# An audio tower on one core: the token-pair mean folded into the conv weights, one copy of x, and the head's vectors and weight halves made in another way

## The chip, the cores and the metric

The program runs on one core of one Trainium2 chip. Times are device microseconds of one execution. The kernel before took 1121.77 us as the median of three runs (1119.6 to 1124.04). The profile is of one execution with a span of 1124.6 us.

## The reference

`x` is (8, 750, 256). Each pair of neighbouring tokens becomes one token, so there are 8 batches of 375 tokens. The part that the change touches is the first function:

```
xb = hidden_states.reshape(B, L // 2, 2, D)
x = einsum('btki,oik->bto', xb, conv_w) + conv_b
x = x + xb.mean(axis=2)
mu = x.mean(-1);  var = mean(square(x - mu))
h = (x - mu) * rsqrt(var + 1e-5) * ln_gamma + ln_beta
```

Then come causal attention (16 heads of 64, W_qkv 256 x 3072, W_out 1024 x 256) on the layer norm of h, added to h, and a mixture of 8 experts (each 256 to 2 x 1024, gated by a sigmoid, back to 256) on another layer norm, with one expert per token chosen by a router, added again. Everything is float32.

## The kernel before

**Two phases.** Phase one takes the 8 batches one after the other: conv, two layer norms, q, k and v, the 16 heads, the output matrix, the router, and the sending of token rows to HBM sorted by expert. Phase two runs 31 slots of 128 sorted rows through the experts. A matmul of float32 precision is made of three cheaper ones (`mm3`, which shows as L1121 like every other matmul): each operand is held as a high half (`wq_hi`, rounded by a copy on ScalarE, ACT in the profile) and a low half (`wq_lo`, the difference, made on VectorE, DVE, or on GpSimd, POOL). Conv itself is plain float32: four matmuls of 256 columns for each of three units of 125 tokens.

**What sets the order.** Each engine runs its own written program; they meet through semaphores. `emit(b, rels)` is written once for each engine and lays down what belongs to one turn: the heads of batch `b`, the conv, norms and first q, k, v of batch `b + 1` (rel 1), and the end of batch `b - 1` (rel -1). The table `UNITS` says between which heads each small matmul unit stands. `phase_one` calls `emit(-1, (1,))`, which is the start, with no heads over it, then `emit(0)`, a loop over batches 1 to 6, and the last two turns. Three PSUM banks (`aux`) go round among the units, so the third conv unit waits (`free_bank`) until the first has been taken out. An engine that waits holds everything written behind the wait.

**The mean of a pair.** `x_in` holds a second copy of `x` with tokens on partitions. `sum_steps` (L331) adds the two tokens (L334) and twice the bias (L336) into `xsum`; `take` of a conv unit (L795) adds half of it to the matmul's result in PSUM and writes `u`. At the start VectorE runs `sum_steps`, after a broadcast load of `conv_b` and its doubling (L759); in every later turn GpSimd runs it first (L540), then the splits of expert weights (L534).

**The expert weights.** While the heads run, each batch also splits one expert: SP loads a chunk of 128 x 512, ACT rounds it (`raw_hi`), GpSimd takes the difference (`raw`, L534), SP stores both; 12 chunks for each batch.

**The start.** SP issues all loads in one row: `xT_in`, `wc`, `x_in`, the bias, two pieces of `wq_raw`, gamma and beta (both broadcast to 128 partitions), four pieces of `wq_raw`, the router's two, and `wo_raw`. ACT makes the six `wq_hi` and then `wo_hi` as they land. The low halves of q and k are made by VectorE (`low_halves`, L761) between its norm steps, those of v by GpSimd (`low_half_v`, L522), then `wo_lo` in one instruction (L562). GpSimd also computes the power -1/2 for each norm (`rstd`, L549 and L558). VectorE's normalising instruction is L830: `z` from `u`, then `n` from `h`.

## Time and profile before

| | |
|---|---|
| median of three runs | 1121.77 us (1119.6 to 1124.04) |
| span of the profiled execution | 1124.6 us; its own time beside the span is not given |
| TensorE busy, matmul | 1013.4 us (90%) |
| VectorE, ScalarE, GpSimd busy | 832.9, 551.6, 275.2 us |
| chain that ended last | PE 65%, DVE 17%, issue 7%, ACT 5%, DMA 3% |
| the split of a chunk, L534, 96 times | 125.6 us, mean 1308 ns |
| SP's loads of split expert weights, 16 times | 3072 KB each, about 10.5 us to landing |
| HBM read and written | 110.54 and 64.55 MB |

In the rows the engines are PE (TensorE matmul), PEld (its weight load), DVE, ACT, POOL, and SPq, ACTq, POOLq for what an engine issues. A name such as `aux<-wc,xT_in` says what is written and from what. Rows of the timeline have start, length, engine, line, operation; in brackets stands how long the engine was idle before and what ended it; x3 means three instructions merged, and the length then runs from the first's start to the last's end. Rows of one line have minimum, median and maximum length in ns, then the first and last start in us. A row of the windows has the window, its length, the busy time of PE, PEld, DVE, ACT and POOL with their counts, the granted clock, the DMA share and GB/s.

### The profile page before, as it was taken

The page shows a single profiled execution, that of the slowest core. Times are in us where ns is not written, and L with a number is a line of the kernel's source. Part 1 is how long each engine was busy: PE and PEld are TensorE (multiplying, and loading weights), DVE is VectorE, ACT ScalarE, POOL GpSimd, SP SyncE. Part 2 cuts the span into 40 slices and gives each one's busy share as a digit, 9 for nine tenths or more (in the row PEclk, how much of TensorE's full clock was granted, in tenths as well). Part 3 has the DMA queues.
Part 4 walks back from the last instruction along what each step waited for, and adds up shares of the span by engine and source line. Part 5 has one row for each costly group of instructions (what it writes and reads, how often), then busy time and mean ns, then how long its engine had stood idle before and what let it go on. Part 6 is the DMA issues. An engine that isn't in the chain of part 4 may idle for free.

```text
span 1124.6 us, 24696 instructions
## 1 busy us (share of the span) xinstructions
PE 1013.4 (90%) x6862; PEld 895.9 (80%) x6863; DVE 832.9 (74%) x2524; ACT 551.6 (49%) x1557; POOL 275.2 (24%) x227
## 2 busy tenths in 40 slices
PE   3399999989989989999998999997199999999996
PEld 2388898888889878888888889886178888888886
DVE  4779878878878987887887897874356666666664
ACT  2167556756665764765665576672022222222221
POOL 1524324143232332413314322211101111111111
PEclk7599999999999999999999999997599999999999
DMA  8145433434423523433343342446784757774110
GB/s 261 59 141 166 154 130 125 140 112 139 168 84 112 190 79 122 137 126 127 131 150 111 114 140 85 141 150 254 242 340 144 284 193 298 303 303 187 37 32 11
DMA packets 77909, 174.90 MB, mean 156 GB/s; under 512 B 11662, under 2 KB 34322, under 8 KB 74768
## 3 DMA queue, kind: packets, MB, share of 16 engines
q1 hardware_dynamic: 61488, 154.81, 39.1%
q0 software_dynamic: 7424, 11.15, 3.3%
q10 hardware_dynamic: 8928, 8.19, 2.5%
q8 instruction: 22, 0.36, 0.1%
q14 instruction: 47, 0.39, 0.1%
HBM read 110.54 MB, written 64.55 MB: 156 GB/s over the span
## 4 chain that ended last, share of the span: by engine, by line
PE 65%; DVE 17%; issue 7%; ACT 5%; DMA 3%; SPq 1%; POOL 0%; DVEq 0%; ACTq 0%; POOLq 0%
PE aux L1121 35%; PE sA L1121 10%; PE sB L1121 6%; PE pv L1261 6%; DVE probs L872 3%; DVE probs L883 3%; DVE qz_lo L780 3%; PE tA L1248 2%; ACT probs L634 2%; PE tB L1248 2%; DVE n L830 2%; DMA xs<-token_rows 1%; ACT qz_hi L598 1%; DMA bias<-in_conv_b 1%; PE tA L1335 1%
## 5 line engine op out<-in xcount | busy, mean ns | idle before, releaser
L634 ACT ACTIVATE probs<-probs,nmax 125x125 f32<-125x125 f32 (+2 forms) x384 | 189.0, 495 | 66.8 <-DVE nmax L872 66.2
L534 POOL TENSOR_TENSOR raw<-raw,raw_hi 128x512 fp32r<-128x512 f32 x96 | 125.6, 1308 | 223.3 <-ACT raw_hi L598 223.3
L883 DVE TENSOR_SCALAR probs<-probs,rinv 125x125 f32<-125x125 f32 (+2 forms) x384 | 153.5, 456 | 4.5
L692 ACT ACTIVATE sg<-gs 128x512 f32<-128x512 f32 x62 | 39.2, 632 | 199.0 <-DVE gs L1078 199.0
L872 DVE CUSTOM_DVE_ANT_0 probs<-sA,mask 125x125 f32<-125x125 f32 (+1 forms) x256 | 105.8, 413 | 24.8 <-issue 17.3
L1121 PE MATMUL aux<-nT_hi,wq_hi 128*128 128x376 f32 x256 | 93.6, 366 | 9.1 <-ACT n2T L598 4.7
L585 POOL DMA_INDIRECT out_rows<-yo,ids x31 | 30.2, 974 | 289.9 <-DVE yo L1096 289.9
L1261 PE MATMUL pv<-probsT,vv 125*64 125x375 f32 (+2 forms) x768 | 98.7, 392 | 1.9 <-ACT probsT L598 1.6
L1121 PE MATMUL sA<-kk_hi,qz_hi 128*125 128x130 f32 (+1 forms) x256 | 85.7, 335 | 14.7 <-DVE nmax L872 9.3
L1121 PE MATMUL aux<-ew,actT_hi 128*128 x496 | 95.7, 291 | 0.5 <-DVE ys L1090 0.5
L598 ACT ACTIVATE aT_hi<-pv 128x375 fp32r<-128x375 f32 x64 | 31.0, 484 | 132.1 <-PE pv L1261 132.1
L888 DVE COPY probsT<-tB 125x375 f32<-125x375 f32 x128 | 69.1, 540 | 26.2 <-PE tB L1248 25.7
L780 DVE TENSOR_TENSOR qz_lo<-aux,qz_hi 64x376 fp32r<-64x376 f32 x128 | 69.6, 544 | 24.0 <-ACT qz_hi L598 23.1
L1121 PE MATMUL aux<-nT_hi,wq_lo 128*128 128x376 f32 x256 | 86.6, 338 | 0.0
L1121 PE MATMUL aux<-nT_lo,wq_hi 128*128 128x376 f32 x256 | 86.4, 337 | 0.0
L1261 PEld LDWEIGHTS pv<-probsT,vv 125*64 125x64 f32 x768 | 51.2, 139 | 43.7 <-issue 24.2
L1121 PE MATMUL aux<-ew,xsT_hi 128*128 x248 | 78.3, 397 | 0.0
L1121 PE MATMUL sA<-kk_hi,qz_lo 128*125 128x130 f32 (+1 forms) x256 | 78.2, 305 | 0.0
L1121 PE MATMUL sA<-kk_lo,qz_hi 128*125 128x130 f32 (+1 forms) x256 | 78.0, 305 | 0.0
L1248 PE MATMUL tA<-ident,probs 125*125 125x125 f32 x384 | 68.1, 286 | 10.1 <-DVE probs L883 9.2
L1121 PEld LDWEIGHTS aux<-ew,actT_hi 128*128 128x128 f32 x496 | 75.6, 189 | 0.8 <-issue 0.7
L598 ACT ACTIVATE qz_hi<-aux 64x376 fp32r<-64x376 f32 x128 | 61.0, 476 | 31.1 <-PE aux L1121 30.4
(201 smaller groups left out, 2864.6 us busy)
## 6 DMA issues: line engine op xcount, KB each, us to landing
raw<-in_w SPq DMA_DIRECT2D x96, 256.0 KB, 3.3
expert_w_hi<-raw_hi SPq DMA_DIRECT2D x96, 256.0 KB, 2.0
expert_w_lo<-raw SPq DMA_DIRECT2D x96, 256.0 KB, 2.4
ew<-expert_w_hi SPq DMA_DIRECT2D x8, 3072.0 KB, 10.6
ew<-expert_w_lo SPq DMA_DIRECT2D x8, 3072.0 KB, 10.3
ew<-in_b SPq DMA_DIRECT2D x8, 1024.0 KB, 4.7
xT_in<-in_xT SPq DMA_DIRECT2D x8, 750.0 KB, 4.8
x_in<-in_x SPq DMA_DIRECT2D x8, 750.0 KB
```

What stands on the lines that cost most here:

```text
L534: pool.tensor_tensor(raw[:, i, :].bitcast(F32R), raw[:, i, :], raw_hi[:, i, :].bitcast(F32), ALU.subtract).then_inc(chunk_lo_made, 1)
L585: pool.indirect_dma_start(out, bass.IndirectOffsetOnAxis(ids[:, par:par + 1], 0), yo[:, par, :], None, bounds_check=T - 1, oob_is_err=Fals ...
L598: return nc.scalar.activation(dst, src, ACT.Copy)
L634: last = nc.scalar.activation(s, s, ACT.Exp, bias=nmax[:, h % 4, t:t + 1], scale=-1.0, accum_out=rsum[:, h % 4, t:t + 1])
L692: nc.scalar.activation(sg[:, j, :], gs[:, j, :], ACT.Sigmoid).then_inc(gated, 1)
L780: last = V.tensor_tensor(qz_lo[half, index % 2, a, :], src[half, 0:LP], qz_hi[half, index % 2, a, :].bitcast(F32), ALU.subtract)
L872: V.tensor_tensor_reduce(out=probs[:, h % 4, o:o + n], in0=bk[0:TP, bo:bo + n], in1=mask[0:TP, L - n:L], scale=-HD ** -0.5, scalar=3e38, o ...
L883: last = V.tensor_scalar(s, s, rinv[:, h % 4, t:t + 1], None, ALU.mult)
L888: V.tensor_copy(probsT[:, h % 2, L:2 * L], tB[0:TP, 0:L]).then_inc(probsT_dve, 1)
L1121: return nc.tensor.matmul(o, l, r, start=start, stop=stop)
L1248: last = nc.tensor.transpose(bk[0:TP, o:o + TP], probs[:, h % 4, c:c + TP], ident[0:TP, 0:TP])
L1261: last = nc.tensor.matmul(pv[a * HD:(a + 1) * HD, first:L], vv[:, p // 2 % 2, j, c:c + HD], probsT[:, a, o:o + n], start=(j == 0), stop=(j ...
```

## The change

- The mean of a pair is the same as a matmul with half an identity, so 0.5 is added to the diagonals of the four conv weight blocks (four VectorE instructions at the start, after `wc` has landed and `ident` is made). `x_in`, `xsum` and `sum_steps` go, and the second copy of `x` is no longer loaded. Taking a conv unit becomes one addition of the bias.
- `conv_b`, `gamma`, `beta` and `router_b` are loaded into one partition (`vec`) by four DMAs on ACT's queue, with `router_w` behind them. Two float32 matmuls with a row of ones spread them over the partitions into the PSUM banks `pv` and `tA`, ahead of conv on TensorE; ACT copies them out in four instructions ahead of its `wq_hi`.
- The low halves of q go to GpSimd and stand ahead of its first `rstd`; those of k and v to VectorE, one after the first statistics, one after `n`, two after `nT_lo`. `wo_lo` is made in eight instructions, after `n` is done.
- Some tiles change places in SBUF (`probsT`, `wo_hi`, `wo_lo`).

```
-            engine.tensor_tensor(xsum[:, :, :], x_in[:, :, 0:D], x_in[:, :, D:], ALU.add).then_inc(xsum_step, 1)
...
-                sp.dma_start(x_in[:, :, :], src.rearrange("t p d -> p t d")).then_inc(x_landed, 16)
-            sp.dma_start(bias2[:, :], conv_b.partition_broadcast(128)).then_inc(bias_landed, 16)
...
+            def low_half_q(c):
+                cols = slice(0, H * HD)
+                pool.wait_ge(w_hi_made, 1 + c)
+                pool.tensor_tensor(wq_lo[:, c, cols], wq_raw[:, c, cols], wq_hi[:, c, cols].bitcast(F32),
+                                   ALU.subtract).then_inc(w_lo_q_made, 1)
...
-                if 1 in rels and not first:
-                    pool.wait_ge(conv_taken, nth(b, NT, NT - 1))
-                    sum_steps(pool, b + 1)
+                if first:
+                    low_half_q(0)
+                    low_half_q(1)
...
+                    pool.wait_ge(normed, 2)
                     pool.wait_ge(wo_halved, 1)
-                    pool.tensor_tensor(wo_lo[:, :, :], wo_raw[:, :, :], wo_hi[:, :, :].bitcast(F32),
-                                       ALU.subtract).then_inc(wo_halved, 1)
+                    for c in range(NP):
+                        last = pool.tensor_tensor(wo_lo[:, c, :], wo_raw[:, c, :], wo_hi[:, c, :].bitcast(F32),
+                                                  ALU.subtract)
+                    last.then_inc(wo_halved, 1)
...
+            for k, src in enumerate((conv_b, gamma, beta)):
+                ac.dma_start(vec[0:1, k * D:(k + 1) * D], src.unsqueeze(0)).then_inc(vec_landed, 16)
+            ac.dma_start(vec[0:1, 3 * D:], router_b.unsqueeze(0)).then_inc(vec_landed, 16)
+            ac.dma_start(rw[:, :, :], router_w.rearrange("(c p) e -> p c e", p=128)).then_inc(router_landed, 16)
+            ac.wait_ge(vec_spread, 1)
+            copy(bias[:, :], pv[:, 0:D])
...
+            ve.wait_ge(wc_landed, 16)
+            for c in range(4):
+                o = c % 2 * 128
+                last = V.scalar_tensor_tensor(out=wc[:, c, o:o + 128], in0=ident[:, :], scalar=0.5,
+                                              in1=wc[:, c, o:o + 128], op0=ALU.mult, op1=ALU.add)
+            last.then_inc(wc_made, 1)
...
-                    V.scalar_tensor_tensor(out=u[:, index, :], in0=xsum[:, index, :], scalar=0.5,
-                                           in1=src[0:TP, 0:D], op0=ALU.mult, op1=ALU.add).then_inc(conv_taken, 1)
+                    V.tensor_tensor(u[:, index, :], src[0:TP, 0:D], bias[0:TP, :], ALU.add).then_inc(conv_taken, 1)
...
+            pe.wait_ge(ones_made, 1)
+            pe.wait_ge(vec_landed, 64)
+            mm(pv[:, 0:2 * D], ones_row[0:1, :], vec[0:1, 0:2 * D], True, True)
+            mm(tA[:, 0:D + E], ones_row[0:1, :], vec[0:1, 2 * D:], True, True).then_inc(vec_spread, 1)
             phase_one(pe, emit)
```

GpSimd's program at the start, up to the first chunk splits, before:

```order
L549 TENSOR_TENSOR rstd<-veps,halfs 125x3 [waits veps_made]
L526 TENSOR_TENSOR wq_lo<-wq_raw,wq_hi 128x1024 [waits w_hi_made]
L558 TENSOR_TENSOR rstd<-veps,halfs 125x3 [waits veps_made]
L526 TENSOR_TENSOR wq_lo<-wq_raw,wq_hi 128x1024 [waits w_hi_made]
L562 TENSOR_TENSOR wo_lo<-wo_raw,wo_hi 128x2048 [waits wo_halved]
L334 TENSOR_TENSOR xsum<-x_in 125x768 [waits x_landed,conv_taken]
L336 TENSOR_TENSOR xsum<-xsum,bias_77 125x768 [waits xsum_step]
```

and the same place now:

```order
L509 TENSOR_TENSOR wq_lo<-wq_raw,wq_hi 128x1024 [waits w_hi_made] x2
L532 TENSOR_TENSOR rstd<-veps,halfs 125x3 [waits veps_made]
L539 TENSOR_TENSOR rstd<-veps,halfs 125x3 [waits veps_made]
L544 TENSOR_TENSOR wo_lo<-wo_raw,wo_hi 128x256 [waits wo_halved,normed]
L544 TENSOR_TENSOR wo_lo<-wo_raw,wo_hi 128x256 x7
```

Two `wq_lo` stand ahead of the first `rstd` instead of behind each, `wo_lo` is in eight pieces with a wait for `normed`, and the sums are gone, here and at the top of the loop over the batches.

VectorE's program from the second norm's statistics (`veps` of `h`) to the first q unit, before:

```order
L826 TENSOR_SCALAR veps<-mv 125x3 [waits aggr_made1]
L767 TENSOR_TENSOR wq_lo<-wq_raw,wq_hi 128x1024 [waits w_hi_made]
L830 TENSOR_SCALAR n_62<-h_75,mv,rstd 125x256 [waits rstd_made]
L830 TENSOR_SCALAR n_62<-h_75,mv,rstd 125x256 x2
L767 TENSOR_TENSOR wq_lo<-wq_raw,wq_hi 128x1024 [waits w_hi_made]
L790 TENSOR_TENSOR nT_lo<-aux,nT_hi 128x2x125 [waits nT_hi_taken,pe_nT] x3
L767 TENSOR_TENSOR wq_lo<-wq_raw,wq_hi 128x1024 [waits w_hi_made]
L780 TENSOR_TENSOR qz_lo<-aux,qz_hi 64x376 [waits q_hi_taken,pe_q,router_landed]
```

and now:

```order
L822 TENSOR_SCALAR veps<-mv 125x3 [waits aggr_made1]
L826 TENSOR_SCALAR n_60<-h_73,mv,rstd 125x256 [waits rstd_made]
L826 TENSOR_SCALAR n_60<-h_73,mv,rstd 125x256 x2
L765 TENSOR_TENSOR wq_lo<-wq_raw,wq_hi 128x1024 [waits w_hi_made]
L788 TENSOR_TENSOR nT_lo<-aux,nT_hi 128x2x125 [waits nT_hi_taken,pe_nT] x3
L765 TENSOR_TENSOR wq_lo<-wq_raw,wq_hi 128x1024 [waits w_hi_made] x2
L778 TENSOR_TENSOR qz_lo<-aux,qz_hi 64x376 [waits q_hi_taken,pe_q]
```

The `wq_lo` between `veps` and `n` is gone, and two stand behind `nT_lo` instead of one.

TensorE's first rows now (before, conv's stood first and waited for `wc_landed`):

```order
L1112 MATMUL pv<-vec,ones_row 128x512 [waits vec_landed,ones_made]
L1112 MATMUL tA<-vec,ones_row 128x264
L1112 MATMUL aux<-wc,xT_in 125x256 [waits wc_made,xT_landed]
L1112 MATMUL aux<-wc,xT_in 125x256 x3
L1112 MATMUL aux<-wc,xT_in 125x256 [waits wc_made,xT_landed]
L1112 MATMUL aux<-wc,xT_in 125x256 x3
L1112 MATMUL aux<-wc,xT_in 125x256 [waits wc_made,xT_landed,conv_taken]
```

The two spreading matmuls stand ahead of conv, so conv waits for the vectors too.

## Rows read from the trace of the kernel before

**Rows 1.** Chain of waits, start to 48 us: start us, length us, what
```profile
2.62 14.03 DMA bias<-in_conv_b
19.61 3.79 PE aux L1121 x8
23.42 0.43 DVE u L795
25.05 1.80 POOL rstd L549
26.88 3.09 DVE z L830 x3
35.67 8.75 DVE n L830 x3
44.50 0.66 PE aux L1205 x2
```

**Rows 2.** Instructions by time at the start; then two lines' own rows
```profile
19.24 1.06 ACT L598 ACTIVATE wq_hi<-wq_raw 128x1024 fp32r<-128x1024 f32 x1 [0.23 <-DMA wq_raw<-in_w_qkv]
26.83 2.34 POOL L526 TENSOR_TENSOR wq_lo<-wq_raw,wq_hi 128x1024 fp32r<-128x1024 f32 x1
37.90 4.54 POOL L562 TENSOR_TENSOR wo_lo<-wo_raw,wo_hi 128x2048 fp32r<-128x2048 f32 x1
51.22 1.11 DVE L780 TENSOR_TENSOR qz_lo<-aux,qz_hi 64x376 fp32r<-64x376 f32 x2 [2.32 <-ACT qz_hi L598]
...
L830 DVE TENSOR_SCALAR n<-h,mv,rstd x24: 401/404/4581, 35.7 to 663.1; 125x256 f32 x18, 125x256 f32<-125x256 f32 x6
...
L549 POOL TENSOR_TENSOR rstd<-veps,halfs x8: 849/849/1794, 25.1 to 634.7; 125x3 f32<-125x3 f32 x8
```

**Rows 3.** Busy us of the engines in one batch's window
```profile
317.00:408.00 91.00, 86.44 (x631) 77.24 (x628) 75.43 (x258) 57.40 (x174) 29.38 (x22) 1.00 0.40 130
```

**Rows 4.** Conv's matmul records in two windows; then the window 7 to 15
```profile
L1121 PE MATMUL aux<-wc,xT_in x5: 631/631/631, 7.6 to 9.3; 128*125 128x256 f32 x5
L1121 PE MATMUL aux<-wc,xT_in x6: 379/380/607, 11.4 to 12.7; 128*125 128x256 f32 x6
...
7.00:15.00 8.00, 6.08 (x16) 4.55 (x16) 0.00 (x0) 0.00 (x0) 0.00 (x0) 1.00 1.04 231
```

**Rows 5.** ACT-queue loads in the chain; conv's begin, taking `u`
```profile
810.77 2.14 DMA xs<-token_rows
824.78 13.93 DMA xs<-token_rows
...
7.02 6.08 PE L1121 MATMUL aux<-wc,xT_in 128*125 128x256 f32 x16 [7.02 <-DMA wc<-in_conv_w]
...
L795 DVE SCALAR_TENSOR_TENSOR u<-xsum,aux x24: 402/420/422, 19.1 to 632.4; 125x256 f32<-125x256 f32 x24
```

**Rows 6.** A batch head by time; sixth pair of sums; L334; L883 total
```profile
230.21 0.62 ACT L598 ACTIVATE raw_hi<-raw 128x512 fp32r<-128x512 f32 x1
230.38 3.09 DVE L883 TENSOR_SCALAR probs<-probs,rinv 125x125 f32<-125x125 f32 x3
233.22 1.37 POOL L534 TENSOR_TENSOR raw<-raw,raw_hi 128x512 fp32r<-128x512 f32 x1
233.52 0.59 PE L1248 MATMUL tA<-ident,probs 125*125 125x125 f32 x3 [1.04 <-DVE probs L883]
235.12 0.45 PE L1121 MATMUL aux<-nT_hi,wq_hi 128*128 128x376 f32 x1 [0.68 <-DVE kk_lo L785]
...
125.58 0.59 PE L1248 MATMUL tA<-ident,probs 125*125 125x125 f32 x3 [1.54 <-DVE probs L883]
...
134.59 0.87 DVE L883 TENSOR_SCALAR probs<-probs,rinv 125x125 f32<-125x125 f32 x3
...
L334 POOL TENSOR_TENSOR xsum<-x_in x7: 1832/1849/1872, 42.4 to 598.9; 125x768 f32<-125x768 f32 x7
...
sum 725.00, DVE 153.46; mean DVE 19.18
```

More of the change, by code:

```diff
@@ L77, in event, with tower @@
     return index[0] * NT + index[1] if kind == "v" else index
-def tower(nc, xT, x, conv_w, conv_b, gamma, beta, w_qkv, w_out, router_w, router_b,
+def tower(nc, xT, conv_w, conv_b, gamma, beta, w_qkv, w_out, router_w, router_b,
           w1, b1, w2, b2, out):
@@ L121, in tower @@
         xT_in = sb("xT_in", [128, 4, L])
-        x_in = sb("x_in", [TP, NT, 2 * D])
+        wc = sb("wc", [128, 4, D])
         x_end = cursor[0]
-        wc = sb("wc", [128, 4, D])
-        xsum = sb("xsum", [TP, NT, D])
         u = sb("u", [TP, NT, D])
@@ L137, in tower @@
         probs = sb("probs", [TP, 4, 2 * L])
+        probsT = sb("probsT", [TP, 2, 2 * L])
         attention_end = cursor[0]
-        probsT = sb("probsT", [TP, 2, 2 * L])
+        wo_hi = sb("wo_hi", [128, NP, D], F32R)
+        wo_lo = sb("wo_lo", [128, NP, D], F32R)
+        wout_end = cursor[0]
         n2T_start = cursor[0]
         n2T = sb("n2T", [128, 2, L])
-        wo_hi = sb("wo_hi", [128, NP, D], F32R)
-        wo_lo = sb("wo_lo", [128, NP, D], F32R)
         h1 = sb("h1", [TP, 2 * NT * D])
         rw = sb("rw", [128, 2, E])
-        bias2 = sb("bias2", [128, D])
+        bias = sb("bias", [128, D])
+        vec = sb("vec", [1, 3 * D + E])
+        ones_row = sb("ones_row", [1, 128])
         gam = sb("gam", [128, D])
@@ L185, in tower @@
         attn_start = cursor[0]
-        assert x_end - phase_start >= BLOCK * 4 and attention_end - phase_start >= 2 * BLOCK * 4
+        assert x_end - phase_start >= BLOCK * 4
+        assert attention_end - phase_start >= (BLOCK + WCOLS) * 4 and wout_end - phase_start >= 2 * BLOCK * 4
         aT_hi = sb("aT_hi", [128, NP, L], F32R)
@@ L363, in load_x @@
                 src_T = xT[:, :, 0:L] if first else xT[:, :, bass.ds(b * L, L)]
-                src = x[0] if first else x[bass.ds(b, 1)].rearrange("a t p d -> (a t) p d")
                 sp.dma_start(xT_in[:, :, :], src_T).then_inc(xT_landed, 16)
@@ L552, in emit @@
                     scale_shift(pool, b + 1)
-                if first:
-                    low_half_v(0)
                 split(b, (7, 8), rels)
@@ L598, in copy @@
                 return nc.scalar.activation(dst, src, ACT.Copy)
+            for k, src in enumerate((conv_b, gamma, beta)):
[4 more added lines that the diff above has]
+            copy(bias[:, :], pv[:, 0:D])
+            copy(gam[:, :], pv[:, D:2 * D])
+            copy(bet[:, :], tA[:, 0:D])
+            copy(rb[:, :], tA[:, D:D + E]).then_inc(vec_made, 1)
             for i in range(3):
@@ L925, in emit @@
                         if 0 not in rels:
-                            low_halves(range(2, 3))
+                            low_halves(range(3, 4))
                     for un in units_of(places[2], rels):
@@ L944, in emit @@
                         if 0 not in rels:
-                            low_halves(range(1))
+                            low_halves(range(2, 3))
                     if p == 5 and -1 in rels:
@@ L954, in emit @@
                         norm_stats(1, b + 1, stats_made, nth(b + 1, 2 * NT, 2 * NT - 1), veps_made)
-                        if 0 not in rels:
-                            low_halves(range(1, 2))
                     if p == 7 and -1 in rels:
@@ L1371, in _ @@
             phase_two(pe, slot)
-INS = ["xT", "x", "conv_w", "conv_b", "gamma", "beta", "w_qkv", "w_out", "router_w", "router_b",
+INS = ["xT", "conv_w", "conv_b", "gamma", "beta", "w_qkv", "w_out", "router_w", "router_b",
        "w1", "b1", "w2", "b2"]
```

47 lines of the change are left out of this document (12 added, 35 removed).

## The prediction

> **What bounds the kernel now.** I read the chain of waits first, then the instructions in order of time, then the windows. The chain names the resource of each stretch. From 0 to 48 us TensorE does almost nothing: the chain goes through the broadcast load of `conv_b` (issued at 2.62, landed 14.03 us later), the doubling of the bias, the two sums into `xsum`, the third conv unit, GpSimd's power for `rstd`, and two sets of three normalising instructions that take 3.09 and 8.75 us [rows 1]. Three such instructions undisturbed should take about 1.2 us, since the median of one is 0.404 us [rows 2]. From 53 us on the span is TensorE's: 86.4 us busy of the 91 of a batch [rows 3]. What is left there to gain is where TensorE waits at the head of a batch, and the only part of the change that reaches the batches is the removal of GpSimd's two sums [rows 6]. The second half of the program (31 expert slots, 840 to 1124 us) is untouched, and I cost it at nothing.
>
> **Why an instruction of VectorE grows.** In the first normalising set VectorE runs beside GpSimd's `wq_lo` (26.83 to 29.17); the second begins at 35.67 beside another `wq_lo`, runs beside all of `wo_lo` (37.90 to 42.44) and the first `xsum` (1.85 more), and ends at 44.4 [rows 1, 2, 6]. It ends when the third of GpSimd's instructions does: each of its own three was held for a whole one of GpSimd's. The Trainium skill, "SBUF — State Buffer", section "SBUF: two separate sides", says that VectorE and GpSimd share a port pair, taken whole by whichever starts first; the trace agrees here (8.75 us against 1.2).
>
> **Start, part by part.** The path of the new start is: vectors land, two spreading matmuls, conv, statistics, normalise.
> - Vectors: five small issues on ACT's queue. For an issue I allow 0.5, an allowance without a row that lies inside the bounds below: from 0.8 us on, the fourth is out at 2.8. The nearest rows for landing are two 128 KB loads on ACT's queue: 2.14 us on a quiet chip and 13.93 while SP's 3 MB loads run [rows 5]. A 1 KB vector has one row to move where these have 128, so I take 2.14 plus 1: landed at 5.9. Bounds: 4.9 and 16.7.
> - Spreading matmuls: 776 columns in fp32. Conv's 256-column matmul is two records 0.43 apart, so 0.85 us cold [rows 4]; 776/256 × 0.85 = 2.6. They end at 8.5.
> - Fold: four VectorE instructions 128 wide after `wc` landed (conv's first matmul, which waited for it, begins at 7.02). A 256-wide one takes 0.42 [rows 5], so 0.22 each, 0.9: ready at 7.9. The matmuls, not the fold, release conv at 8.5: 1.5 later than before.
> - Conv: before, the third unit waited for the first to be taken, which waited for `xsum`, so TensorE stood from 13.1 (7.02 + 6.08) to 19.6 and ran the third unit, four matmuls, in 3.79 us, the low level of its clock [rows 1, 5]. Now the first unit is taken as soon as it and ACT's four copies are done (8.6 + 4 × 0.4 = 10.2), and nothing interrupts TensorE. The records of the first two units came 0.43 us apart up to 9.3 and half that in the second window [rows 4], so there the clock had risen from its low level (1.2 GHz) to its high one (2.4) while TensorE worked, though the column of the granted clock has 1.00 for the whole of 7 to 15. All low, the twelve matmuls end at 8.5 + 12 × 0.85 + 0.1 = 18.8; all high at 13.7. I take 14.5, because the rise came inside the first two units before, and the spreading matmuls now run ahead of them. So the third `u` begins at 14.5 instead of 23.42.
> - First `rstd`: 1.63 us from there as before (23.42 to 25.05), so wanted at 16.1. GpSimd now first makes both q halves, 2.34 each, from ACT's `wq_hi` copies. Before, the second of these copies began at 19.24 [rows 2], with 0.75 MB of `x` and 128 KB of `conv_b` ahead of its data. At the 231 GB/s of 7 to 15 us [rows 4] these are 3.9 us; the halves would be done at 19.24 + 1.06 - 3.9 + 2.34 = 18.7. If the data never lag, ACT's copies after 10.2 set the pace: 10.2 + 1.06 + 2 × 2.34 = 15.9. I take 17.0. What is queued behind them on GpSimd is just this `rstd`, and VectorE waits for it.
> - The power takes 0.85 alone [rows 2] but 1.80 in the start, since VectorE's `wq_lo` was begun just ahead. That stays at the first `rstd` (z at 18.9) and goes at the second: -0.9.
> - z: 3.09 becomes 1.24 (-1.85), ending at 20.1. From there to n were 5.7 us (29.97 to 35.67), now 0.9 less, 4.8: n begins at 24.9 and takes 1.24 instead of 8.75 (-7.5). First transpose at about 26.2, not 44.50: 18.3 us earlier.
> - Given back: `wo_lo` is now eight pieces of 4.54/8 = 0.57 us after n. VectorE makes three `wq_lo` of 1.22 in that stretch. Two of them, before one, stand between nT_lo and the first qz_lo, where VectorE was idle for 2.32 us [rows 2]: one more takes 1.22 of it, two collisions of 0.57 the rest, and one ahead of nT_lo may shift that. I charge 0.3. Start: **-18.0**, bounds -14 (slow halves, low clock) and -21.
>
> A rule speaks against the pieces: the same section of the Trainium skill counts a VectorE instruction with two SBUF inputs, as `wq_lo` is, among those that a GpSimd one which reads SBUF holds. By the rule the charge would be 0.6, without it zero.
>
> **Batches.** GpSimd's two sums, 1.85 and 1.96 us, run seven times, and six of them among the heads [rows 6]. At five batch heads the three divides take 2.87 to 3.09 us against 0.87 free (one row of the five stands here); TensorE then stands 1.04 us for them and 0.68 for kk_lo behind them. For the sixth pair of sums, at 121 us, TensorE stands 1.54 us [rows 6]. Take the sums away and GpSimd's own chunk split is next: ACT's raw_hi copy ends at 230.83, the third divide would begin about 230.9. If the split is first, the divide ends 1.37 later and the gain is 0.9; if the divide is first, both idles go: 1.7. I take 1.3 × 5 = 6.5, plus 1.5 for the sixth: **-8**. Bounds: -2 (every divide meets the split fully and only the sixth gains) and -10 (1.7 × 5 + 1.5: all this idle goes). Of `u`, one 0.42 instruction replaces another. The `x` loads, 0.75 MB each, are hidden by the batch before, whose work covers them: the 5 us that one takes has 90 us of TensorE's work over it [rows 3].
>
> **Sum.** -18 - 8 = -26. The page gives the profiled execution's span, 1124.6, and no other time of it: the span would be 1098.6. It lies 2.8 above the median of the runs, 1121.77; against that median 1095.8, say 1096.
>
> **Rivals.**
> 1. The split takes the sums' place: at each batch head the divide is held as before. For: ACT's copy ends within 0.1 us of the divide. Against: one GpSimd instruction instead of two, 1.37 instead of 3.8. -18 - 2 = -20: 1102.
> 2. The vectors are late, kept back by SP's big loads as the 13.93 us load was. Conv starts as much later: (16.7 - 5.9) = 10.8; the clock then matters less. -26 + 10.8: 1107. For: SP now issues all of `wq` right behind `wc`, on shared DMA engines. Against: one row, not 128. The Trainium skill, "DMA: Bandwidth & Descriptors", section "Issuing engines are not separate DMA queues", says that loads of different issuers run on the same 16 engines and interleave. That is this rival's rule; the 13.93 us row agrees with it, the 2.14 row shows only that a quiet chip is quick.
> 3. Slower: new collisions. The 96 chunk splits keep their place behind ACT's copies, but all phases shift. Now the divides' total is 153.5 us [rows 6] against 128 × 0.87 = 111.4; 5 × 2.1 + 1.5 of the excess are the sums', so some 30 belong to splits and z, h. If splits newly hold a divide for 1 us each on TensorE's path, 26 new hits out of 96 cancel the gain; at 40 the time is 1096 + 40 = 1136. Against: each split follows a copy that stands at a fixed place among the heads.
> 4. TensorE's clock stays low through conv and the q halves are slow: -14 - 8: 1100.
>
> **Chances.** Forecast 0.50 (own range 1090 to 1100), rival 1 0.13, rival 4 0.17, rival 2 0.11, no net effect for some unseen reason 0.04, rival 3 0.05. The range of 8 in 10 goes from 1089 (both outer bounds, -31, is 1091, and the runs before spread by 2 each way) to 1109 (it holds rival 2). What a measurement of this kernel tells from no change is about 0.5%, 5.6 us: faster 0.91, same 0.04, slower 0.05.
>
> **What would show it.** After: the first transpose of n at 24 to 31 us; u's third instruction near 14.5 (18.9 if the clock stayed low); z and n sets of 1.2 us; first `rstd` waiting for veps (my 16.1) or for GpSimd's q halves; the vectors' matmul at 5 to 7 (rival 2: over 12). In the batches divides at the head of about 1 or 2 us, period 92 becoming 90.5. If the first transpose comes after 36 us, or the batches keep their period, the forecast is wrong.

## The result and the profile after

The changed kernel takes 1080.53 us (median of four runs, 1080.4 to 1085.54) against 1120.68 us (four runs, 1116.8 to 1124.04): a ratio of 0.9652, 95% interval 0.9624 to 0.968. It is 40 us faster, where 26 were forecast, and lies 8.5 us below the range. The profiled execution took 1080.5 us with a span of 1078.7. The lines of its page that answer to the table of before:

```profile
span 1078.7 us, 24641 instructions
PE 1003.8 (93%) x6866; PEld 890.0 (83%) x6867; DVE 811.9 (75%) x2526; ACT 551.2 (51%) x1561; POOL 250.4 (23%) x220
PEclk8899999999999999999999999995699999999998
q14 instruction: 22, 0.18, 0.1%
PE 73%; DVE 13%; issue 6%; ACT 4%; SPq 1%; DMA 1%; ACTq 0%; DVEq 0%; POOLq 0%; POOL 0%
```

TensorE's share rose from 90% to 93%. The fourth line counts packets of instructions: the profile calls queue 14 one of instructions, and in the experiments below its count changes with VectorE's program alone, so I read it as VectorE's fetching of its own code. Before it read:

```profile
q14 instruction: 47, 0.39, 0.1%
```

There are 25 packets fewer, each of 8192 bytes. They take no bandwidth to speak of, and I had passed over the line.

**The start.** The chain of waits of the new kernel (start, length, what), to set beside [rows 1]:

```profile
2.12 4.24 DMA vec<-in_router_b
6.36 0.14 issue
6.49 2.04 PE pv L1112 x2
8.53 0.88 PE tA L1112 x2
9.41 7.98 PE aux L1112 x24
17.41 0.44 DVE u L792
17.85 9.98 issue
27.83 0.66 PE aux L1196 x2
```

The timeline fills the 9.98 us that the chain calls "issue":

```profile
11.47 4.68 POOL L509 TENSOR_TENSOR wq_lo<-wq_raw,wq_hi 128x1024 fp32r<-128x1024 f32 x2 [8.55 <-ACT wq_hi L581]
19.05 1.80 POOL L532 TENSOR_TENSOR rstd<-veps,halfs 125x3 f32<-125x3 f32 x1 [2.89 <-DVE veps L822]
20.88 1.06 DVE L826 TENSOR_SCALAR z<-u,mv,rstd 125x256 f32<-125x256 f32 x3 [0.78 <-POOL rstd L532]
26.67 1.06 DVE L826 TENSOR_SCALAR n<-h,mv,rstd 125x256 f32<-125x256 f32 x3 [0.97 <-POOL rstd L539]
27.81 8.43 POOL L544 TENSOR_TENSOR wo_lo<-wo_raw,wo_hi 128x256 fp32r<-128x256 f32 x8 [1.18 <-DVE n L826]
```

The first transpose of `n` begins at 27.83 instead of 44.50: 16.7 us earlier. The scores begin as much earlier (53.82 to 37.11), so nothing of it was given back. Of the 16.7, 6.0 lie ahead of the third `u` (23.42 to 17.41) and 10.7 behind it.

**The batches.** What TensorE waited for from 200 to 600 us before (in total, times, longest):

```profile
PE sA L1121 <- DVE nmax L872: 7.0, 5, 1.5
PE tA L1248 <- DVE probs L883: 4.0, 6, 1.0
PE aux L1121 <- ACT n2T L598: 3.1, 4, 0.8
PE aux L1121 <- DVE kk_lo L785: 2.7, 4, 0.7
```

and after:

```profile
PE aux L1112 <- ACT n2T L581: 3.1, 4, 0.8
PE sA L1112 <- DVE kk_lo L783: 1.5, 4, 0.4
PE aux L1112 <- DVE qz_lo L778: 0.9, 5, 0.2
PE tA L1239 <- DVE probs L879: 0.5, 3, 0.2
```

The second and fourth lines of before are those that I priced. The first and largest, 1.4 us a turn, I had not priced, and it is gone too. It comes from here, VectorE's first instruction after its loop's turn, before and after (the bracket is its idle time ahead of it):

```profile
411.93 0.29 DVE L872 CUSTOM_DVE_ANT_0 probs<-sA,mask 125x125 f32<-125x125 f32 x1 [3.10 <-issue]
```

```profile
380.07 0.29 DVE L868 CUSTOM_DVE_ANT_0 probs<-sA,mask 125x125 f32<-125x125 f32 x1 [0.59 <-issue]
```

"<-issue" means that no semaphore held it; I call this idle time VectorE's stop. The one shown of before runs from 408.83 to 411.93, and the trace has a packet of queue 14 beginning about 1 us into it, as into those of the other four turns. In the turn from 409.81 to 501.39 the view of the DMA queues has

```profile
q14 instruction: 5, 0.04, 0.1%
```

and in the turn of after, from 380.45 to 468.39, no line of queue 14 at all. One whole turn of the loop, from the first row sent to HBM to that of the next turn (window, length, busy PE, PEld, DVE, ACT, POOL, clock, DMA share, GB/s), before:

```profile
409.81:501.39 91.58, 87.03 (x636) 77.68 (x634) 76.05 (x261) 57.39 (x174) 29.33 (x22) 1.00 0.39 129
```

and after:

```profile
380.45:468.39 87.94, 86.34 (x635) 77.49 (x633) 74.22 (x262) 57.21 (x174) 25.44 (x21) 1.00 0.39 125
```

A turn is 3.64 us shorter: 2.95 less idle time of TensorE (4.55 to 1.60) and 0.69 less in its matmuls' records, of which there are as many.

**Where the 45.9 us between the two spans lie:** 16.7 in the start; 3.7 from there to the loop, of them about 1.7 a stretch of TensorE's low clock level (1.2 GHz) at 128 us; 18.2 in five turns; 3.3 in two more such stretches, at 295 and 572 us, inside the loop; 0.4 up to the end of the batches; 3.6 after them. That last stretch takes 325 to 330 us in all the traces of this study, whatever was changed, so its share is none of the change's. The profiled execution of before was also slower than all four timed ones; the medians are 40.2 apart. Such a stretch shows in the clock column of a window of before:

```profile
293.00:298.00 5.00, 4.62 (x26) 3.43 (x27) 4.79 (x15) 2.19 (x7) 1.52 (x2) 0.72 1.01 343
```

### The profile page after: what moved, and what is told of

Same layout as the page of the kernel before. It is cut to its first block, busy times and chain, and to the rows that moved or that the text cites. A ratio compares the mean times of both kernels' runs of the same rounds, so it can differ in the third digit from the quotient of the medians.

```text
span 1078.7 us, 24641 instructions
## 1 busy us (share of the span) xinstructions
PE 1003.8 (93%) x6866; PEld 890.0 (83%) x6867; DVE 811.9 (75%) x2526; ACT 551.2 (51%) x1561; POOL 250.4 (23%) x220
## 4 chain that ended last, share of the span: by engine, by line
PE 73%; DVE 13%; issue 6%; ACT 4%; SPq 1%; DMA 1%; ACTq 0%; DVEq 0%; POOLq 0%; POOL 0%
PE aux L1112 40%; PE sA L1112 11%; PE sB L1112 7%; PE pv L1252 6%; DVE probs L868 3%; PE tA L1239 3%; DVE probs L879 3%; PE tB L1239 2%; ACT probs L626 2%; DVE qz_lo L778 2%; PE tA L1330 1%; PE tB L1330 1%; ACT qz_hi L581 1%; DVE n L826 1%; ACT probsT L581 1%
## 5 line engine op out<-in xcount | busy, mean ns | idle before, releaser
L879 DVE TENSOR_SCALAR probs<-probs,rinv 125x125 f32<-125x125 f32 (+2 forms) x384 | 140.3, 426 | 4.5
L626 ACT ACTIVATION_READ_ACCUMULATOR probs<-probs,nmax 125x1 f32 x384 | 72.4, 188 | 0.0
```

The lines of the kernel that those rows point to most:

```text
L626: last = nc.scalar.activation(s, s, ACT.Exp, bias=nmax[:, h % 4, t:t + 1], scale=-1.0, accum_out=rsum[:, h % 4, t:t + 1])
L879: last = V.tensor_scalar(s, s, rinv[:, h % 4, t:t + 1], None, ALU.mult)
```

## The experiments

Two questions: what a turn of the loop gained, and what the start did. Theory 1: in the loop, the sums and VectorE's long stop together give all of it. Rival: something else of the change does (tiles moved, the new `u`, no `x_in` load), or the stop is an effect of the sums. Theory 2, of the start: the bias was late because `x` lay ahead of it in the queue; its rival: because a broadcast to 128 partitions is slow. Each ratio is against runs of the kernel before that were made beside it: their medians were 1120.14 (experiments 1, 2, 3, 7), 1119.9 (4, 6, 8, 9) and 1121.32 (5, 10 and the first two kernels of 11); beside the last three kernels of 11 there was a single run, 1116.67. Each time below stands against 1080.53 from another group of runs, so a difference of a few us between two kernels is less certain than its own interval.

**1. VectorE's code moved by eight instructions.**

```
+            for _ in range(8):
+                ve.sem_inc(waits_passed, 1)
             ve.wait_ge(pool_const, N_CONST)
             ve.wait_ge(vec_made, 1)
             phase_one(ve, emit)
```

> The changed kernel with 8 semaphore increments that nobody waits for added to VectorE's program ahead of the loop over the batches; nothing in the loop is changed. Code theory: in the kernel before, VectorE fetched its loop's instructions anew in every turn (instruction queue q14: 47 packets against 22 after) and stood 3.1 us at each turn against 0.6 after; whether it does depends on how many instructions it has and where the loop begins, not on the sums. Then 8 instructions more bring the fetches back: q14 above 40 packets, about 3.1 us idle at each of five turns, batch period up from 87.95 by 1.5 to 2.5 us, time up by 8 to 14 us to 1089 to 1095. Port theory (all the gain in the batches comes from the sums on GpSimd no longer holding VectorE's divides): 8 cheap instructions at the start do nothing, q14 stays near 22, time 1080 to 1082.

Measured: 1091.2 us (1089.69 to 1093.16), 0.9731 [0.969, 0.9772]. 47 packets, a stop of 3.1, and a turn of 89.44. VectorE's loop now begins 347 instructions into its program, where it began at 339 (its place, below). The increments are over before anything waits for VectorE (first transpose 27.44). So 10.7 us of the change's gain hang on where VectorE's loop begins, and the kernel with the long stop lies 29 us under before, near the forecast and inside its range.

```profile
q14 instruction: 47, 0.39, 0.1%
PE sA L1114 <- DVE nmax L868: 7.2, 5, 1.7
387.64:477.08 89.44, 86.47 (x636) 77.50 (x634) 74.15 (x261) 57.31 (x174) 25.58 (x20) 1.00 0.39 123
```

**2. The same with 112.**

> The changed kernel with 112 such semaphore increments on VectorE at the same place, where it waits for conv. It tells the position of the loop from the mere count of added instructions. Code theory with a position that repeats with the 8 KB of one fetch (128 instructions of 64 bytes, so 112 more is like 16 fewer): no fetches in the loop, q14 near 22 to 24, turn idle 0.6, time 1080 to 1083 plus at most 2 us if the increments reach beyond VectorE's wait. If the count decides and not the position: fetches as with 8, 1089 to 1096. Port theory: 1080 to 1083.

Measured: 1089.2 us (1087.62 to 1091.74), 0.9725 [0.9682, 0.9768]: 22 packets, stop 0.6, turns of 87.9. This many increments outlast the wait that they stand beside, so the start is 5.7 us later (first transpose 33.50). Of the rest of the 8.7 us the profiled execution has 2.7 in the stretch behind the batches, where nothing was changed. In the loop it is the kernel after again: it isn't the number of instructions ahead, but their place.

**3. The 112 in the kernel before.**

> The kernel before with 112 such semaphore increments on VectorE ahead of its wait for the broadcast conv_b, where it is idle for 10.6 us. Nothing else is changed, the sums on GpSimd stay. Code theory: the loop moves to a place where it is not fetched anew, q14 falls from 47 to about 25, the turn idle from 3.1 to 0.6, the period from 91.6 to 89 to 90, and the time from 1120.7 to 1106 to 1112; the rest of the period to 87.95 is the sums' part. Port theory: no change, 1119 to 1122.

Measured: 1128.88 us (1126.04 to 1130.06), 1.0076 [1.0053, 1.0099]: 0.76% slower, though the stop went from 3.1 to 0.6 and the packets from 47 to 22. (Of the 8.7 us, 1.2 are the increments' at the start: first transpose 45.68.) The divides took the wait over. Without the stop they begin early enough to run beside both of GpSimd's sums, where in before they took 2.87 to 3.09 [rows 6]:

```profile
PE tA L1250 <- DVE probs L885: 10.4, 5, 2.6
319.91 4.61 DVE L885 TENSOR_SCALAR probs<-probs,rinv 125x125 f32<-125x125 f32 x3
320.44 1.85 POOL L334 TENSOR_TENSOR xsum<-x_in 125x768 f32<-125x768 f32 x1
322.37 1.93 POOL L336 TENSOR_TENSOR xsum<-xsum,bias 125x768 f32<-125x768 f32 x1
324.57 0.59 PE L1250 MATMUL tA<-ident,probs 125*125 125x125 f32 x3 [2.54 <-DVE probs L885]
410.67:503.76 93.09, 88.28 (x636) 78.98 (x634) 77.91 (x262) 57.43 (x174) 29.24 (x23) 0.98 0.39 126
```

The wait for `nmax` is gone, that for the divides grew from 4.0 to 10.4, and within 2.3 us behind each the granted clock falls to its low level for 3.4 us, once 6.8 (mean of the turn 0.98). My expectation of a gain failed: with the sums present, the stop cost nothing.

**4. The kernel before without the sums.**

```
-                    sum_steps(pool, b + 1)
+                    pool.wait_ge(x_landed, nth(b + 1, 1, 0) * 16)
+                    pool.sem_inc(xsum_step, 1)
+                    pool.sem_inc(xsum_step, 1)
```

> The kernel before without GpSimd's two sums in the turns after the start (GpSimd waits for x_in as before and increments xsum_step twice); batches 1 to 7 then take their pair mean from batch 0. VectorE's program is untouched, so it still fetches its loop anew (q14 47 packets). It isolates the sums. From the changed kernel with 8 increments more, whose period was 89.45 with fetches and no sums, I expect a period of 89.4 to 89.6 against 91.6, three divides of 0.87 at the batch head, and the time 13 to 17 us under the kernel before (1104 to 1107). If the sums' part is only TensorE's own idle that the prediction counted (1.3 a turn): period 90.3, time 1111 to 1113.

Measured: 1108.63 us (1104.51 to 1109.63), 0.9896 [0.9859, 0.9933]. The kernel leaves the sums of batch 1 out too, and the first of these ran beside `n` in the start; so `n` is shorter and the first transpose comes at 43.30, 1.2 earlier than before. The fetches and the stop stay:

```profile
35.95 7.25 DVE L832 TENSOR_SCALAR n<-h,mv,rstd 125x256 f32<-125x256 f32 x3 [0.75 <-POOL rstd L560]
PE sA L1123 <- DVE nmax L874: 7.2, 5, 1.7
399.50:488.96 89.46, 86.49 (x636) 77.51 (x634) 74.05 (x261) 57.27 (x174) 25.60 (x21) 1.00 0.41 132
```

A turn is 2.12 us shorter: 1.58 of idle time (4.55 to 2.97) and 0.54 of records. My 1.3, and even my bound of 1.7, counted idle time alone.

**5. Both: no sums, and 112 increments.**

> The kernel before with GpSimd's two sums of every later batch left out (the pair mean of batches 1 to 7 is then taken from batch 0), and with 112 increments ahead of VectorE's first wait. It completes a square: before (sums, long stop) has a period of 91.6; sums gone, long stop 89.46; sums, short stop 93.1 with a low clock in every turn. Theory one, the two causes together are the whole of what the loop gained: period 87.95 as in the kernel after, and against the kernel with only the sums gone (1108.6) 6 x 1.5 = 9 us less, plus up to 5 back for the increments at the start: 1099 to 1105. Theory two, something else of the change (tiles moved in SBUF, the u instruction, no x_in load) gives part of the 3.65 us of a turn: the period stays at 88.5 or more.

Measured: 1098.91 us (1098.1 to 1100.41), 0.9809 [0.9781, 0.9836], 22 packets.

```profile
398.26:486.23 87.97, 86.36 (x636) 77.48 (x634) 74.21 (x262) 57.20 (x174) 25.39 (x20) 1.00 0.41 134
```

That is the turn of the kernel after, to 0.03 us: no other part of the change shows in it. The square of turns is 91.58 (both), 93.09 (stop gone, with the low clock), 89.46 (sums gone), 87.97 (neither). The two don't add: the stop's removal is worth 1.5 only once the sums are gone, and the sums are worth 2.1 with the stop present and 5.1 without it. Where I give each a share, it is in the order sums first.

**6. The weight halves in their old order, in the kernel after.**

```
                 if first:
-                    low_half_q(0)
-                    low_half_q(1)
...
+                    low_half_q(0)        # v's, behind the first rstd
...
+                    low_half_q(1)        # v's, behind the second
...
-                        low_halves(range(4, 6))
+                        low_halves(range(3, 4))
```

> The changed kernel with the old order of the weight halves: q and k on VectorE between its norm steps, v on GpSimd behind each rstd; wo_lo stays in eight pieces behind n. Theory, the port pair: z meets the first v half (up about 1.9 us or until it ends), the second rstd meets a q half (up 0.9), n meets the second v half (up 1.3 to 2.3). First transpose at 31.5 to 33 instead of 27.8, time up 4 to 5 us. If only the split of wo_lo counts: first transpose within 1 us of 27.8. VectorE's instruction count is unchanged, so q14 stays near 22.

Measured: 1087.91 us (1081.89 to 1090.67), 0.9724 [0.9686, 0.9761]. The first transpose comes 3.9 later, as expected, the median 7.4, more than expected; the profiled execution took 1081.9, the other four 1087 to 1091, and what they had on top isn't shown. Its `z` and `n` again run beside a `wq_lo` of GpSimd:

```profile
19.80 3.08 DVE L826 TENSOR_SCALAR z<-u,mv,rstd 125x256 f32<-125x256 f32 x3 [0.79 <-POOL rstd L529]
28.52 3.07 DVE L826 TENSOR_SCALAR n<-h,mv,rstd 125x256 f32<-125x256 f32 x3 [0.75 <-POOL rstd L538]
31.68 1.07 PE L1198 MATMUL aux<-ident,n 125*128 125x125 f32 x4 [15.39 <-issue]
```

From third `u` to first transpose are 15.3 us here, 10.4 in the kernel after and 21.1 in before. The new order of the halves gives 4.9; the other 5.7 are the difference between `n` at 3.07 here and 8.75 with `wo_lo` and a sum beside it [rows 1].

**7. `wo_lo` in one instruction, without its wait for `n`.**

```
-                    pool.wait_ge(normed, 2)
...
+                    pool.tensor_tensor(wo_lo[:, :, :], wo_raw[:, :, :], wo_hi[:, :, :].bitcast(F32),
+                                       ALU.subtract).then_inc(wo_halved, 1)
```

> The changed kernel with wo_lo made by one GpSimd instruction and without its wait for n, as before the change. If GpSimd holds VectorE's normalising instructions for whole instructions of its own: wo_lo starts right behind the second rstd, the second of the three n instructions ends with it, the n set takes 4.5 to 5.5 us instead of 1.06, the first transpose moves from 27.8 to about 31.5 to 32.5, time up by 3 to 4.5 us. If splitting wo_lo gave nothing (n would be short anyway, since the q and v halves are out of its way): within 0.5 us of the changed kernel.

Measured: 1090.31 us (1084.04 to 1093.17), 0.9709 [0.9659, 0.9759].

```profile
26.12 4.49 POOL L542 TENSOR_TENSOR wo_lo<-wo_raw,wo_hi 128x2048 fp32r<-128x2048 f32 x1
26.19 5.22 DVE L823 TENSOR_SCALAR n<-h,mv,rstd 125x256 f32<-125x256 f32 x3 [0.97 <-POOL rstd L539]
```

GpSimd was 0.07 us ahead, and `n` takes 5.22 instead of 1.06. The first transpose comes at 31.52, 3.7 later. The time rose by 9.8, more than the 3 to 4.5 expected: the profiled execution has three stretches of low clock in the batches, where the kernel after has none, and the stretch behind the batches is 3.5 longer.

**8. The vectors by broadcast loads on SP in their old places, but with no `x_in` load ahead of them; no spreading matmuls and no copies of them.**

```
+            sp.dma_start(bias[:, :], conv_b.partition_broadcast(128)).then_inc(vec_landed, 16)
...
-            mm(pv[:, 0:2 * D], ones_row[0:1, :], vec[0:1, 0:2 * D], True, True)
-            mm(tA[:, 0:D + E], ones_row[0:1, :], vec[0:1, 2 * D:], True, True).then_inc(vec_spread, 1)
```

> The changed kernel with conv_b, gamma, beta and router_b loaded by broadcast DMAs on SP's queue in their old places, straight into their tiles; the spreading matmuls, ACT's four copies and the four one-partition loads are left out. Theory 1, the vectors' new way is what brought the start forward: the broadcast bias still lands late (12 to 15 us), the first u waits for it, the third conv unit after it, and TensorE's clock falls in between; first transpose at 30 to 33 instead of 27.8, time up 3 to 6 us. Theory 2, the bias was late before only because x lay ahead of it: it lands at 8 to 9, conv starts at 7.9 instead of 9.4, and the start is 1 to 1.5 us earlier. VectorE has one instruction more ahead of its loop (340); if that brings the fetches back, q14 shows 47 packets and the time has 8 to 10 us on top, which I then take off by the trace.

Measured: 1079.86 us (1077.3 to 1083.86), 0.9648 [0.961, 0.9687], the same as the kernel after.

```profile
8.42 6.91 PE L1111 MATMUL aux<-wc,xT_in 128*125 128x256 f32 x24 [8.42 <-DVE wc L752]
15.36 0.42 DVE L789 TENSOR_TENSOR u<-aux,bias 125x256 f32<-125x256 f32 x1 [0.84 <-PE aux L1111]
```

The bias, behind `xT_in` and `wc` as before but without the 0.75 MB of `x_in` between, landed 6.9 us after its issue, against 14.03 before [rows 1], and conv waited only for the fold: theory 2 holds, and the spreading by matmuls gained nothing. That it is the place in the queue, and not the bytes in flight, isn't shown: in before `gam`, issued 2.7 us behind the bias on the same queue, landed 2.2 us ahead of it.

**9. The bias alone spread ahead of conv, k's half behind `n`, `wo_lo` behind four of VectorE's.**

```
-            mm(pv[:, 0:2 * D], ones_row[0:1, :], vec[0:1, 0:2 * D], True, True)
...
+            mm(pv[:, 0:D], ones_row[0:1, :], vec[0:1, 0:D], True, True).then_inc(vec_spread, 1)
...
+                if kind == "conv" and index == NT - 1 and isinstance(b, int) and b < 0:
+                    mm(tB[:, 0:2 * D], ones_row[0:1, :], vec[0:1, D:3 * D], True, True)
```

> The changed kernel with three more edits of the start. Only the bias is spread ahead of conv; gamma, beta and router_b are spread behind the third unit (TensorE then idles anyway). The k half that stood beside the first rstd moves behind n, and wo_lo waits for the four halves of VectorE. Expected by parts: conv begins when wc is folded, 7.9 to 8.0 instead of 9.4 (-1.4); the first rstd takes 0.86 instead of 1.80 (-0.9); nT_lo and qz_lo no longer meet wo_lo pieces (-0.4). First transpose at 25.3 to 26, time 1077.5 to 1078.5 against 1080.5. If GpSimd's q halves then hold the first rstd (they end at 16.15 in the changed kernel, from ACT's copies, which now start earlier), part of the 1.4 is lost. If the 340th instruction of VectorE brings the fetches back, 8 to 10 us more and q14 at 47.

Measured: 1079.13 us (1077.88 to 1082.97), 0.9632 [0.9602, 0.9662]. The first transpose comes at 25.79, 2.0 earlier than after, and its loop begins at place 340, with 22 packets; the median is 1.4 us lower, above the 1077.5 to 1078.5 expected, and the ranges of the runs overlap.

**10. Experiment 8 with the order of 9.**

```
-                        low_halves(range(4, 6))
+                        low_halves(range(3, 6))
...
-                    pool.wait_ge(normed, 2)
+                    pool.wait_ge(w_lo_made, 4)
```

> The kernel after with its vectors broadcast to 128 partitions by DMAs on SP's queue (bias ahead of x), no spreading matmuls and no copies of them, the low half of k moved behind n, and wo_lo waiting for one more of VectorE's halves. If the two parts add: first transpose of n at 24.9 (25.84 with the broadcast alone, 27.83 in the kernel after), 22 packets of instructions, period 87.95, and 1078 us against 1080.5. If VectorE's order gives nothing: 1079.9 as with the broadcast alone. If the changed place of VectorE's loop brings the fetches back, 47 packets, a stop of 3.1 and 1088 to 1090.

Measured: 1079.74 us (1079.12 to 1084.54), 0.9646 [0.9618, 0.9673]. The first transpose came at 26.42, not 24.9, since its conv ran longer at the low clock (8.39 us against 6.91). The parts don't add, and 8, 9 and 10 are all the same as the kernel after by this measurement. I have no version that beats it.

**11. Where the stop comes from.** Five more places of VectorE's loop, by 4, 96, 103, 108 and 141 increments at the place of experiment 1, each of one run.

> The kernel after, with four increments of an unused count on VectorE ahead of its first instructions, beside its wait for the constants. VectorE's loop over the batches keeps its instructions but begins four places later in its program (343 ahead of it; 339 in the kernel after, 347 in the one with eight, where fetches and the long stop came back; 343 in the kernel before, which has them). Theory of position: whether VectorE's loop is fetched again each turn depends only on where it begins; so here, at 343, it is: about 47 packets on the instruction queue, a stop of VectorE at the loop's turn of about 3.1 us, period of a batch 89.4, and 1088 to 1092 us. Theory of length: the loop's own length (360 instructions here, 362 before) decides, and the kernel with eight was an accident of something else: 22 packets, stop of 0.6, period 87.9, 1080 us.

> As the last, but with 96 increments, sixteen fewer than in the kernel that had the short stop with 112 (435 instructions ahead of the loop against 451). Theory of position, with code fetched in blocks of 8192 bytes, 64 bytes for each instruction (both sizes are my reading of the packets): the loop's 360 instructions span three blocks or four by where it begins, modulo 128 places: 339 and 451 are 83 and 67, 343 and 347 are 87 and 91, and 435 is 51. If what counts is an end of the loop in one block more, the bound lies between 83 and 87, and 51 lies on the quick side: 22 packets, a stop of 0.6 and a period of 87.9, with the start 4 to 5 us later than after. Theory of a narrow window: only some starts are quick, and 51 is not among them: 47 packets, a stop of 3.1, a period of 89.4.

> The kernel after with 108 increments on VectorE ahead of its wait for the constants: its loop now begins at place 447. Quick starts so far: 339, 340, 451, 455; slow ones: 343, 347, 435. Theory A, blocks of 128 instructions (8192 bytes, the packets' size, at 64 bytes for one): a loop of 360 fits three blocks from 25 starts out of 128, and those that hold the known ones run from about 60 to 86 modulo 128; 447 is 63: quick. Theory B, blocks of 256 (16 KiB, two of them held: the Trainium skill's figure, "Runtime: NRT & Kernel Launch", section "Instruction fetch mechanics"): the loop fits two blocks from 153 starts out of 256, from about 190 to 342: quick too. Quick means 22 packets of instructions, a period of 87.9 and a stop of 0.6. Theory C, the starts are no window at all but a thing of single places: anything.

> As the last, with 103 increments: place 442, which is 58 modulo 128 and 186 modulo 256. By theories A and B both it lies just outside the window whose other end lies between 340 and 343: slow, 47 packets, and a period of 89.4 or more. If it is quick, the window is wider than the arithmetic of either allows.

> As the last, with 141 increments: place 480, which is 96 modulo 128 and 224 modulo 256. Theory A (blocks of 128, window 60 to 86): slow, 47 packets and a period of 89.4 or more. Theory B (blocks of 256, window 190 to 342): quick, 22 packets, a stop of 0.6 and a period of 87.9. The time says nothing here, since the increments make the start some 8 us later.

| kernel | loop begins at | modulo 128 | q14 packets | stops of VectorE, us | turn, us | time, us |
|---|---|---|---|---|---|---|
| after with 96 increments | 435 | 51 | 47 | 3.1 + 1.0 | 91.2 | 1103.99 |
| with 103 | 442 | 58 | 47 | 3.1 + 1.9 | 93 to 96 | 1117.19 |
| with 108 | 447 | 63 | 22 | 0.6 | 87.9 | 1086.24 |
| with 112 (experiment 2) | 451 | 67 | 22 | 0.6 | 87.9 | 1089.2 |
| before with 112 (experiment 3); without sums (5) | 455 | 71 | 22 | 0.6 | 93.1; 88.0 | 1128.88; 1098.91 |
| after; experiment 8 | 339; 340 | 83; 84 | 22 | 0.6 | 87.9 | 1080.53; 1079.86 |
| before; without sums (4) | 343 | 87 | 47 | 3.1 | 91.6; 89.5 | 1120.68; 1108.63 |
| after with 4 increments | 343 | 87 | 47 | 4.1 | 92.1 | 1100.69 |
| with 8 (experiment 1) | 347 | 91 | 47 | 3.1 | 89.4 | 1091.2 |
| with 141 | 480 | 96 | 48 | 3.1 | 89.4 | 1095.86 |

The place is the number of VectorE's instructions ahead of its loop, which the traces show; the loop has 360 of them, in before and the kernels made from it 362. A packet's 8192 bytes I take as 128 instructions of 64 bytes. (The turns are without a stretch of low clock where there is one such; with 4 and with 103 increments, and in experiment 3, every turn has one. The second stops are those of the last three turns; in the first two they are 3.5 with 96 increments and 4.2 to 4.4 with 103.) The row that costs most, 103 increments, shows what a stop does to TensorE, and the second stop behind the first:

```profile
PE sA L1114 <- DVE nmax L868: 22.4, 5, 6.0
496.33 0.29 DVE L868 CUSTOM_DVE_ANT_0 probs<-sA,mask 125x125 f32<-125x125 f32 x1 [3.37 <-issue]
498.49 0.08 DVE L868 DVE_READ_ACCUMULATOR2_ANT nmax<- 125x1 f32 x1 [1.87 <-issue]
```

Five instructions further, with 108, the same code takes 31 us less. With 4 increments the fetches came as the theory of position has them, but not the rest: a stop of 4.1 and a turn of 92.1, not 3.1 and 89.4, and 8.7 us above the expected range. My reading of 435 as a quick place failed; its rival, a narrow window, held. For the last three the expectations of theory A came true: the loop of 360 instructions is kept if it lies in three blocks of 128, which leaves 25 starts of 128, and the block's border falls between 60 and 62. With 108 and 103 theory B expected the same; 480 alone tells them apart, by one run, and speaks for A. At 343 the loop of after ends one to three instructions beyond a border, and its stop is longer; at 442 it begins two to four ahead of one, at 435 nine to eleven, and both have a second stop, the latter a shorter one. The Trainium skill, "Runtime: NRT & Kernel Launch", section "Instruction fetch mechanics", says that a taken branch to a page that is no longer held forces a fetch before the engine goes on. The stop of 3.1 us with a packet inside it agrees with that. The section's figures are 32 KiB of instruction memory, held as two blocks of 16 KiB; the packets here have 8192 bytes, and place 480, which two blocks of 16 KiB would hold, is slow. An account that fits all rows is four blocks of 8192, the fourth fetched ahead while the third runs: a loop over three blocks then stays whole, and one over four is fetched anew (five packets a turn were measured, 25 in five turns). That the fourth is fetched ahead is argued, not shown, and so is the reason for a fifth packet.

## Why the prediction was wrong

**The start came nearly as forecast; the batches' term was too small, and a second cause stood in no term.** The sum was -18 for the start and -8 for the batches, with bounds -2 and -10. Measured: -16.7 and, between start and end of the batches, -20.6, with 5.0 more from clock stretches.

- **The step that failed is the batches' term, 1.3 × 5 = 6.5 and 1.5 for the sixth pair, in two ways.** First, one turn's sums were worth 2.12 (experiment 4), not 1.3 and not at most 1.7: I added up TensorE's waits beside the divides and `kk_lo`, where its idle time fell by 1.58, and left out that its matmuls' records shrink as well, by 0.54 a turn. For 1.5 at the sixth pair some 2.0 came. Second, 1.5 us a turn came from the stop of VectorE at its loop's turn, when its code is fetched again (experiments 1, 5 and 11); the sum put it at nothing, since I hadn't seen it. The change took four instructions from ahead of the loop and two out of it, and so moved its start from place 343 to 339, past the border of the window. Nothing in the change aims at that: this part of the gain is luck, and with the loop at 347 the same work takes 1091.2 (experiment 1), in the forecast's range. In medians: sums -11.3 (experiment 4), of which 1.2 belong to the start; the stop -11.4 (from there to experiment 5, -9.7, plus the 1.7 that the increments cost its start); the start by the traces -16.7. With the 1.2 counted once these are -38.2 of the -40.2. The two medians of the stop are from different groups of runs; against the runs of before beside each, -9.7 becomes -11.1, so the ledger is good to 1 or 2 us.
- **What the profile offered.** [rows 3] have 4.56 us of TensorE idle in a turn; my terms named 1.7 of it, and I didn't ask for the rest. The waits of the first view above name 1.4 of the rest in one line.
- **The stretches of low clock** I had in no term. Before has three in the batches, after none, for some 1.7 us each. In every turn with a wait of TensorE of 2.4 us and more (experiment 3, and 4 and 103 increments of 11) one comes during it or within 2.3 us behind it. Shorter waits don't tell: experiment 4 has five waits of 1.4 to 1.7 and no such stretch in its batches, while those of before at 295 and 572 and the three of experiment 7 follow a wait of 0.4 for `kk_lo`. Where they fall there isn't settled, so I can't say that the change removed the three of before. The mean granted clock of single executions goes with their times: in the kernel after 0.970 and 0.971 at 1080.4 to 1080.6, and 0.966 at 1085.5.
- **Vectors** landed at 6.36 against 5.9 forecast, spreads ended at 9.4 against 8.5: rival 2 fell.
- **Conv's clock.** Third `u` at 17.41 against 14.5, in the bounds 14.5 to 18.9. The three `u` came at 13.25, 15.69 and 17.41: the first unit took 3.8 (from 9.41), the low level, the last 1.72, the high one. The column of the granted clock has 1.00 for the whole of it, as before [rows 4], so here the pace of the units shows the level and the column doesn't.
- **q halves** were done at 16.15 (forecast 17.0). `rstd` was wanted only at 18.8, and waited for `veps`, as the forecast's first alternative had it; this and the shorter sets (1.06, not 1.24) brought 1.3 of the clock's 2.9 back.
- **`wo_lo` in pieces** cost nothing, against a charge of 0.3 and 0.6 by the rule of the Trainium skill ("SBUF — State Buffer", "SBUF: two separate sides"). The two did hold each other: the eight took 8.43 us beside VectorE's `wq_lo`, 5.62 in experiment 9, where no `wq_lo` runs beside them, and 4.54 in one instruction [rows 2]; VectorE's last two `wq_lo` took 3.50 instead of 2.44. But TensorE had no wait for either: it worked without a gap from the first q unit at 31.64 to the scores. Why the pieces are worth it shows in experiment 7: without them `n` is held for 4.2 us.
- **Rival 1** (the split takes the sums' place) fell: three divides at a batch head take 0.97 us. **Rival 4** fell too: the clock was low for part of conv, but the halves came in time. **Rival 3** fell: TensorE's waits for divides in 400 us went from 4.0 to 0.5. In experiment 3, though, it came true in another form: a wait moved onto the divides.

## What to carry to other kernels

Ask for the idle time of the bounding engine in one whole turn of a loop, and don't stop until waits account for all of it; an idle time "<-issue" at the loop's turn and a line of instruction packets that grows with the turns belong in the sum. An edit that adds or removes a few instructions ahead of a loop can move the time by more than its own work: compare the packets before believing a gain, and try a few starts of the loop by counts nobody waits for. Two waits on one path don't add; remove both before judging either.

## What was not expected of the hardware

- A loop of 360 VectorE instructions was fetched anew each turn, or not at all, by its start alone; on one and the same work that made 1080 to 1117 us, of which 2.3 are the later start that 103 increments cost.
- A stop of VectorE of 3.1 us made a turn 1.5 longer; two of 5 us together made it 5.0 to 8.0 longer, the low clock included (experiment 11, 103 increments).
- Taking such a stop away made the kernel before slower by 0.76%.
- A broadcast load of 1 KB to 128 partitions landed in 14.03 us with 0.75 MB of `x_in` issued ahead of it, and in 6.9 where that load was gone.
